# An adaptive-norm block on eight cores: second adapter product in float32r parts on 128 rows, front tiles decoded two to three blocks later

**Trace summary.** One profiled execution on the slowest core, in us unless ns is written; L12 is line 12 of the kernel. 1 busy time (PEld: TensorE's weight loads), 2 busy tenths in 40 slices (PEclk: granted clock), 3 DMA queues, 4 the chain that ended last, 5 costly groups with the idle time before them and its releaser, 6 DMA issues.

```text
span 786.3 us, 8189 instructions; the slowest of 8 cores (774.2 to 786.3 us)
## 1 busy us (share of the span) xinstructions
PE 703.1 (89%) x2960; PEld 530.8 (67%) x2960; DVE 519.9 (66%) x816; ACT 491.2 (62%) x426; POOL 36.1 (5%) x89
## 2 busy tenths in 40 slices
PE   1798999934758999999999999699999979999998
PEld 1385888823636655565555458588888858888876
DVE  4484968964435699999999976705556665656522
ACT  1012743509101778878877878379999999999500
POOL 0210200000000000000000000200000000000000
PEclk9999999976957999999999999899999999999999
DMA  8898998691483876796576336555352657344001
GB/s 250 295 294 277 323 271 252 200 306 59 126 161 134 225 208 179 201 262 171 170 216 237 138 135 213 168 190 161 139 163 84 199 190 261 121 180 126 1 1 53
DMA packets 58600, 144.26 MB, mean 183 GB/s; under 512 B 6616, under 2 KB 30232, under 8 KB 55592
## 3 DMA queue, kind: packets, MB, share of 16 engines
q1 hardware_dynamic: 50848, 115.89, 48.0%
q0 software_dynamic: 7712, 27.86, 11.5%
HBM read 121.97 MB, written 21.76 MB: 183 GB/s over the span
## 4 chain that ended last, share of the span: by engine, by line
PE 54%; ACT 13%; DVE 13%; DMA 12%; issue 4%; SPq 4%; DVEq 0%; POOL 0%; ACTq 0%; POOLq 0%
PE ps L1280 15%; ACT decs_sb L664 12%; PE ps L1350 9%; PE ps L1365 6%; DMA cods_sb<-dcodes_d 5%; PE ps L1230 4%; PE ps L1257 3%; PE ps L1314 3%; PE ps L1260 2%; DMA wm_sb<-wmod_d 2%; PE ps L1132 2%; DMA wkv_sb<-wkv_d 2%; PE ps L1224 2%; DVE decs_sb L796 2%; DMA xtok_sb<-x_d 2%
## 5 line engine op out<-in xcount | busy, mean ns | idle before, releaser
L664 ACT ACTIVATE decs_sb<-decs_sb,cuts_sb 128x3072 f32<-128x3072 f32 (+2 forms) x170 | 326.1, 1926 | 3.7 <-ACT decs_sb L664 0.4
L1350 PE MATMUL ps<-h_sb,gu_ring_sb 128*128 128x256 f32 (+1 forms) x672 | 151.9, 379 | 0.0
L1350 PEld LDWEIGHTS ps<-h_sb,gu_ring_sb 128*128 128x128 f32 (+1 forms) x672 | 125.9, 187 | 19.2 <-issue 0.3
L753 ACT ACTIVATE pt_sb<-ps 128x512 f32<-128x512 f32 x136 | 80.1, 600 | 38.9 <-PE ps L1257 27.6
L793 DVE TENSOR_SCALAR cods_sb<-cods_sb 128x1024 f32<-128x1024 int32 (+3 forms) x36 | 40.1, 1118 | 89.3 <-ACT decs_sb L664 89.3
L664 ACT ACTIVATE decs_sb<-cods_sb,cuts_sb 128x3072 f32<-128x3072 int32 (+3 forms) x34 | 65.0, 1918 | 28.2 <-DMA cods_sb<-dcodes_d 28.2
L1149 PE MATMUL ps<-xt_sb,wkc_sb 128*128 128x256 f32 x256 | 60.1, 391 | 24.8 <-DVE raw_sb L873 23.9
L1280 PE MATMUL ps<-pt_sb,v_all_sb 128*65 128x512 f32 (+1 forms) x160 | 81.5, 593 | 0.2 <-ACT o_sb_sb L742 0.2
L1365 PE MATMUL ps<-x_sb,d_ring_sb 128*128 128x256 f32 (+1 forms) x352 | 81.2, 384 | 0.0
L796 DVE SCALAR_TENSOR_TENSOR decs_sb<-cods_sb,decs_sb 128x1024 f32<-128x1024 f32 (+3 forms) x36 | 74.7, 2079 | 1.7
L1365 PEld LDWEIGHTS ps<-x_sb,d_ring_sb 128*128 128x128 f32 (+1 forms) x352 | 68.2, 194 | 10.3
(11 more groups left out here) (171 smaller groups left out, 832.0 us busy)
## 6 DMA issues: line engine op xcount, KB each, us to landing
wm_sb<-wmod_d POOLq DMA_DIRECT2D x40, 512.0 KB, 12.8
stash<-decs_sb SPq DMA_DIRECT2D x24, 512.0 KB, 7.3
cods_sb<-gcodes_d SPq DMA_DIRECT2D x21, 512.0 KB, 7.0
cods_sb<-ucodes_d SPq DMA_DIRECT2D x21, 512.0 KB, 6.7
cods_sb<-dcodes_d SPq DMA_DIRECT2D x21, 512.0 KB, 8.4
xt_sb<-xt_d SPq DMA_DIRECT2D x8, 1024.0 KB, 16.3
xtok_sb<-x_d SPq DMA_DIRECT2D x8, 1024.0 KB, 8.2
gu_ring_sb<-stash SPq DMA_DIRECT2D x16, 512.0 KB, 8.3
```

Of the source, the lines that this page charges most:

```text
L664: ins = act.activation(decs[0:rows, b:b + count, 0:cols], source[0:rows, b:b + count, 0:cols], ACT.Prelu, scale=scale, bias=cuts[0:rows, i ...
L753: act.activation(pt[at % PT_RING][:], st_ps[at % ST_BANKS], ACT.Exp, scale=SCALE).then_inc(p_ready, 1)
L1350: last = pe.matmul(out, w[:, k * n:(k + 1) * n], h2[:, k, :], start=(k == 0), stop=False)
```

**Old kernel.**

| | before |
|---|---|
| measured, median of three | 792.69 us (786.93 to 882.64) |
| the profiled execution | 788.11 us, span 786.3 us |
| cores | 774.2 to 786.3 us, granted clock 0.924 to 0.958 |
| PE busy | 703.1 us (89%) |
| VectorE busy | 519.9 us (66%) |
| ScalarE busy | 491.2 us (62%) |
| GpSimd busy | 36.1 us (5%) |
| DMA | 144.26 MB, mean 183 GB/s |

**Reference program.**

```python
mod = (silu(c) @ wmod).reshape(1, 6, 1, -1)          # c: 1 x 1024, wmod: 1024 x 6144
sa, ca, ga, sb, cb, gb = (mod[:, i] for i in range(6))
ga, gb = (clamp of ga and gb away from zero: sign times max(|.|, 0.25))
h = layernorm(x) * (1 + ca) + sa                     # x: 1 x 2048 x 1024
x = x + ga * attention(h, Wq, Wk, Wv, Wo)            # 32 heads of 32, 8 key heads, rotary, causal
h = layernorm(x) * (1 + cb) + sb
# feed-forward: 4-bit weights, 2752 hidden features, adapters of rank 16
Wg, Wu, Wd = (NF4[codes] * absmax per 64, transposed)
y1 = h @ Wg + h @ g_lora_a @ g_lora_b
y2 = h @ Wu + h @ u_lora_a @ u_lora_b
x3 = relu(y1) * y2
x = x + gb * (x3 @ Wd + x3 @ d_lora_a @ d_lora_b)
```

**Change tried.** The adapter product of gate and up was a float32 product on 128 rows, of which 32 hold data. Now the rank-32 rows stand on the partitions four times. `lora_b` is rounded to float32r on all 128 rows, and the lower 64 of the 128 rows, by number the second half, hold what the rounding left over; `z` is split likewise, with its rest on the second and fourth quarter. One float32r product then sums all four pairs of parts. GpSimd loads `lora_b` (four transfers a step), rounds and subtracts it, into two buffers; in steps 8 to 11 it also starts a load of a late modulation tile, after a wait until VectorE has summed the tile that had the buffer. `lora_a` is held four times side by side, so that the first product gives `z` on 128 rows.

In the front the three units of tile 0 are decoded by VectorE behind block 4 and no longer behind block 3, those of tile 1 behind block 7 and no longer behind block 5; ScalarE makes the six passes of tile 1 in blocks 4 and 5 (3 and 4 before) and those of tile 2 behind all blocks (5 and 6 before).

```diff
-UNITS_IN_BLOCK = (0, 0, 0, 3, 0, 3, 0, 0)
-LINES_OF_BLOCK = {1: (0, 0), 2: (0, 1), 3: (1, 0), 4: (1, 1), 5: (2, 0), 6: (2, 1)}
+UNITS_IN_BLOCK = (0, 0, 0, 0, 3, 0, 0, 3)
+LINES_OF_BLOCK = {1: (0, 0), 2: (0, 1), 4: (1, 0), 5: (1, 1)}
...
-                    sp.dma_start(lora_b[i % RING][0:LORA_ROWS, :, 0:width(f)], lora_b_d[:, :, f * P:f * P + width(f)]).then_inc(lora_b_in[i % RING], DMA)
...
-                load_mods(range(MODS_BEFORE_X1, len(MOD_TILES)))
+                load_mods(range(MODS_BEFORE_X1, MODS_BEFORE_X1 + MOD_RING))
+                copies = P // LORA_ROWS
+
+                def load_lora(i):
+                    f = FEED[i]
+                    for copy in range(copies):
+                        pool.dma_start(lora_b[copy * LORA_ROWS:(copy + 1) * LORA_ROWS, :, 0:width(f)],
+                                       lora_b_d[:, :, f * P:f * P + width(f)]).then_inc(lora_b_in, DMA)
+
+                load_lora(0)
+                for i, f in enumerate(FEED):
+                    parts, w = b_parts[i % 2], width(f)
+                    pool.wait_ge(lora_b_in, copies * DMA * (i + 1))
+                    if i >= 2:
+                        pool.wait_ge(up_done, i - 1)
+                    pool.tensor_copy(parts[:, :, 0:w], lora_b[:, :, 0:w]).then_inc(b_rounded, 1)
+                    pool.wait_ge(b_rounded, i + 1)
+                    pool.tensor_tensor(parts[P // 2:P, :, 0:w], lora_b[P // 2:P, :, 0:w], parts[P // 2:P, :, 0:w].bitcast(F32), ALU.subtract)\
+                        .then_inc(b_split, 1)
+                    if i + 1 < NF:
+                        pool.wait_ge(b_split, i + 1)
+                        load_lora(i + 1)
+                    late = MODS_BEFORE_X1 + MOD_RING + i - FIRST_LATE_MOD - 2
+                    if MODS_BEFORE_X1 + MOD_RING <= late < len(MOD_TILES):
+                        load_mods((late,))
...
+                tile_lines(units_of_block[-1] // 3, range(LINES))
                 copy_q(LATE_Q)
...
-                act.activation(z[0:LORA_ROWS, :], z_ps[0:LORA_ROWS, :], ACT.Copy, scale=1 / SIGNED).then_inc(z_copied, 1)
+                act.activation(z[:], z_ps, ACT.Copy, scale=1 / SIGNED).then_inc(z_rounded, 1)
+                act.wait_ge(z_rounded, 1)
+                act.activation(z_parts[:], z[:], ACT.Copy).then_inc(z_rounded, 1)
...
+                dve.wait_ge(z_rounded, 2)
+                for at in (LORA_ROWS, 3 * LORA_ROWS):
+                    rows = slice(at, at + LORA_ROWS)
+                    last = dve.tensor_tensor(z_parts[rows, :], z[rows, :], z_parts[rows, :].bitcast(F32), ALU.subtract)
+                last.then_inc(z_copied, 1)
                 decode(3 * STASHED + DN, 2)
...
                         if u == G:
-                            pe.wait_ge(lora_b_in[i % RING], DMA * (i // RING + 1))
-                        last = pe.matmul(out, lora_b[i % RING][:, u, 0:n], z[:], start=False, stop=True)
+                            pe.wait_ge(b_split, i + 1)
+                        last = pe.matmul(out, b_parts[i % 2][:, u, 0:n], z_parts[:], start=False, stop=True)
                     last.then_inc(up_done, 1)
```

More of the change, by code:

```diff
@@ L272, in adaln_block @@
         cuts, eps = sb("cuts", [P, LINES]), sb("eps", [P, 1])
-        lora_a = sb("lora_a", [P, KD * LORA_ROWS + FULL - LORA_ROWS])
+        lora_a = sb("lora_a", [P, KD, P])
         dlora_a = sb("dlora_a", [P, NF * R + FULL - R])
@@ L327, in adaln_block @@
             z = sb("z", [P, OWN], on=st)
-            lora_b = [sb(f"lora_b{b}", [P, 2, P], on=st) for b in range(RING)]
+            z_parts = sb("z_parts", [P, OWN], F32R, on=st)
+            lora_b = sb("lora_b", [P, 2, P], on=st)
+            b_parts = [sb(f"b_parts{b}", [P, 2, P], F32R, on=st) for b in range(2)]
             dlora_b = sb("dlora_b", [P, D], on=st)
-            used = 2 * RING * D + 2 * KD * OWN + 6 * OWN + RING * 2 * P + D
+            used = 2 * RING * D + 2 * KD * OWN + 6 * OWN + OWN + 3 * 2 * P + D
             sb("gap3", [P, GROUP_BUFS * group_cols + PT_RING * HALF + KD * OWN - used], on=st)
@@ L369, in adaln_block @@
                              "p_used", "o_copied", "rec_step", "wo_in"))
+        b_rounded, b_split, z_rounded = sem("b_rounded"), sem("b_split"), sem("z_rounded")
         zeroed, o_free, wo_used, late_wo_in = sem("zeroed"), sem("o_free"), sem("wo_used"), [sem(f"late_wo_in{k}") for k in range(KD - WO_RING)]
@@ L376, in adaln_block @@
         gu_in, d_in = [sem(f"gu_in{b}") for b in range(2 * RING)], [sem(f"d_in{b}") for b in range(D_RING)]
-        lora_b_in = [sem(f"lora_b_in{b}") for b in range(RING)]
+        lora_b_in = sem("lora_b_in")
         def stores_before(n):
@@ L621, in _ @@
                 load_mods(range(2 * KD, 2 * KD + MOD_RING))
-                pool.memset(lora_a[:, KD * LORA_ROWS:], 0.0)
                 pool.memset(dlora_a[:, (NF - 1) * R:], 0.0).then_inc(zeroed, 1)
-                pool.dma_start(lora_a[:, 0:KD * LORA_ROWS], lora_a_d.rearrange("p k r -> p (k r)")).then_inc(lora_in, DMA)
+                for copy in range(P // LORA_ROWS):
+                    pool.dma_start(lora_a[:, :, copy * LORA_ROWS:(copy + 1) * LORA_ROWS], lora_a_d).then_inc(lora_in, DMA)
                 pool.dma_start(dlora_a[:, 0:(NF - 1) * R], dlora_a_d.rearrange("p f r -> p (f r)")).then_inc(lora_in, DMA)
@@ L638, in _ @@
                 pool.wait_ge(o_done, KD // 2)
-                for b in range(RING):
-                    pool.memset(lora_b[b][:], 0.0)
                 pool.memset(z[:], 0.0)
                 pool.memset(dlora_b[:], 0.0).then_inc(zeroed, 1)
-                load_mods(range(MODS_BEFORE_X1, len(MOD_TILES)))
+                load_mods(range(MODS_BEFORE_X1, MODS_BEFORE_X1 + MOD_RING))
[21 more added lines that the diff above has]
+                        load_mods((late,))
             @block.scalar
@@ L1367, in down @@
                     last.then_inc(d_used, 1)
-                pe.wait_ge(lora_in, 3 * DMA)
+                pe.wait_ge(lora_in, 6 * DMA)
                 for u in (G, U):
@@ L1374, in _ @@
                     pe.wait_ge(h2_ready, k + 1)
-                    last = pe.matmul(z_ps[0:FULL, :], lora_a[:, k * LORA_ROWS:k * LORA_ROWS + FULL], h2[:, k, :], start=(k == 0), stop=(k == KD - 1))
+                    last = pe.matmul(z_ps, lora_a[:, k, :], h2[:, k, :], start=(k == 0), stop=(k == KD - 1))
                     pe.matmul(halves[G], gu_ring[G][:, k * P:(k + 1) * P], h2[:, k, :], start=(k == 0), stop=False, skip_group_check=True)
@@ L1380, in _ @@
                 last.then_inc(gu_used, 2)
-                pe.wait_ge(lora_b_in[0], DMA)
+                pe.wait_ge(b_split, 1)
                 pe.wait_ge(z_copied, 1)
                 for u in (G, U):
-                    last = pe.matmul(halves[u], lora_b[0][:, u, 0:P], z[:], start=False, stop=True, skip_group_check=True)
+                    last = pe.matmul(halves[u], b_parts[0][:, u, 0:P], z_parts[:], start=False, stop=True, skip_group_check=True)
                 last.then_inc(up_done, 1)
```

**Outcome.** Faster: a run takes 1.3% less time than it did.

The changed kernel takes 778.76 us (median of four runs, 778.24 to 779.87) where the kernel before takes 790.47 (median of four, 786.93 to 882.64); the ratio is 0.9868 with a 95% interval of 0.982 to 0.9917. The profiled execution took 779.87 us.

The account below looks back on a forecast made before the run. A chain through VectorE, behind ScalarE's wait, bounds the front; ScalarE's passes pace the feed-forward up to step 9. 788.1 - 16 (front) - 1.3 (feed-forward) = 771 us, called 772 for GpSimd's unmeasured lengths, range 763 to 783.

Parts of the forecast that it names:

- 1.3 us from the feed-forward: Feed-forward: twenty shorter adapter products save 6.2 us, a GpSimd wait at step 11 loses 4.9, net gain 1.3 us.
- The main cause: Front: ScalarE's 24.25 us wait for tile 2's codes holds block 7's square root, VectorE stands 15.13 us; the wait goes.
- The decode of tile 1 as part of the gain: Front: tile 1's decode, about 8.7 us with clamp and scalings, leaves VectorE's chain, running while keys are stored and reloaded.
- The size of the front's term: Front: at most 24 us could go; 16 us taken, with block 7's keys still waiting for tokens.
- The failed step: Front: keys of block 7 begin at an estimated 175 us instead of 188; 16 us taken as gain.
- The new limit of the front: End of front: block 7's keys wait for their tokens, which share the queue with tile 2's codes and stash, until about 175 us.
- The adapter product's price: Feed-forward: a 256-column product falls from 0.43 us in float32 to about 0.12 in float32r, 0.31 less each.
- The wait on GpSimd: Feed-forward step 11: rounding waits for VectorE's modulation sum; the down product starts at about 653, not 648.1, 4.9 us lost.
- The step that missed: Feed-forward: the GpSimd wait was priced for the adapter of step 11, 4.9 us lost.
- GpSimd beside VectorE: Feed-forward: GpSimd's two passes, with four transfers a step, outlast a step or slow VectorE, 1.5 us lost in each.
- The rival of the prediction: Feed-forward: GpSimd's passes too slow, 33 us lost over 22 steps, time about 804 us; chance of slower 0.04.

**Why the prediction was right in its result, and which of its steps missed.**

The kernel went from 790.47 to 778.76 us, ratio 0.9868. The prediction was 772 us with a range of 763 to 783; it gave the way and held the time. It gave a chance of 0.53 to a gain of over 2% and 0.43 to one within 2%, where the measured 1.3% lies. It foresaw 16 us from the front and 1.3 us from the feed-forward, 17.3 together, and the range was wide enough to hold the 10 to 12 us that came. In the front the first score of attention came 12.1 us earlier on the profiled slowest core (225.01 to 212.92 us). In the feed-forward no difference can be seen: the mean of eight cores was 277.8, 277.1 and 277.5 us in three profiles with the float32 product, and 279.2, 277.4 and 276.4 us in three with the new one.

**The main cause: right.** The kernel became faster because ScalarE's six decoding passes of tile 2 no longer stand ahead of a small square root that the front needs. Before, ScalarE stood 24.25 us in its queue before tile 2's codes and only then made the square root of block 7; VectorE waited 15.13 us for that, TensorE 23.89 us for VectorE, on core 0. Moving only these six passes behind the blocks, with VectorE's decodes and the adapter product as before, gave a ratio of 0.9893 (0.9869 to 0.9917), which is the change's gain within the uncertainty. The float32r product alone gave 1.0036 (0.9988 to 1.0084).

**The decode of tile 1 as part of the gain: not shown.** The prediction counted about 8.7 us of VectorE's decode as time that leaves the chain. With only ScalarE's passes moved and that decode still ahead of the last keys, TensorE made queries and keys back to back on a core whose granted clock was 0.81. Once ScalarE's wait is gone, VectorE has slack there: its copy that these keys wait for ended at 178.0 us, 3 us before TensorE came to them. On cores at 0.96 to 1.00 attention started at 204.3 to 210.8 us without this move and at 199.2 to 206.3 us with it, one profile each, so it may give about 5 us there; in the measured time it does not stand out from the uncertainty.

**The size of the front's term: missed, 10.6 us for 16.** The failed step reads the front off a core whose granted clock was 1.00 between 100 and 160 us. In the profiles here a core is in the front mostly at 1.00 or at 0.81 of full speed (60 of 64 cores between 100 and 130 us), and which one changes from run to run, before and after alike. At 0.81 sixteen key products take 8.40 us where they take 6.91. Before, this hardly mattered: cores at 0.81 spent the wait working. One of them (core 4) before the change, TensorE timeline:

```profile
163.83 8.58 PE L1149 MATMUL ps<-xt_sb,wkc_sb 128*128 128x256 f32 x32
172.23 0.71 PE L1125 MATMUL ps<-ident_sb,r_c_sb 128*128 128x128 f32 x4
172.76 8.58 PE L1185 MATMUL ps<-h_sb,wq_sb 128*128 128x256 f32 x32
189.01 10.94 PE L1149 MATMUL ps<-xt_sb,wkc_sb 128*128 128x256 f32 x32 [7.67 <-DVE raw_sb L873]
```

It had 7.67 us to lose, not 23.89, and reached attention at 223.6 us all the same. The wait cost it more than its length: from 185 to 190 us, while TensorE mostly stood, the granted clock read 0.50, the lower of its two levels (1.2 GHz), and the keys behind it took 10.94 us where the earlier ones took 8.58. Both go with the change, 7.7 and 2.4 us. After the change six of eight cores ran at 0.81, five of them reached the score stage at 212.7 to 213.6 us and one at 211.9; the two at 1.00 did so at 202.7 and 209.5 us. Like compared with like, the start of attention moved by 10.6 us on cores at 0.81 (mean 223.5 to 212.9) and by 15.5 us on those at 0.94 to 1.00 (mean 221.6 to 206.1): the 16 us were about right for the kind of core they were read from. The metric takes the slowest, so the gain is that of the cores at 0.81. The 12.1 us of core 0 compare a core at 1.00 before with one at 0.81 after. The same stretch of one core after the change, at 1.00 (core 4):

```profile
167.13 9.04 PE L1181 MATMUL ps<-xt_sb,wkc_sb 128*128 128x256 f32 x32 [9.65 <-DMA xt_sb<-xt_d]
...
202.72 1.19 PE L1256 MATMUL ps<-ks_sb,qs_sb 96*128 96x512 f32 x2 [12.29 <-DMA qs_sb<-qh_scratch]
```

**The new limit of the front: named, and it is there.** The prediction said that the keys of block 7 would then wait for their tokens, at about 175 us. At 1.00 they do, here at 167.1 us after 9.65 us of waiting, and at 173.9 us on the other such core. At 0.81 TensorE arrives at 181.7 us and does not wait; but with 7 of 8 value products of block 4 left out a core at 0.81 waited 5.89 us for that load and began at 180.0 us. Load and TensorE are level, so less work on TensorE alone gained nothing.

**The adapter product's price: right.** The float32 product, two records of together 0.43 us, became one float32r record. The chain of waits of the changed kernel shows it between gate and up:

```profile
707.39 3.45 PE ps L1382 x16
710.85 0.12 PE ps L1386
710.96 3.45 PE ps L1382 x16
```

It is 0.12 us, as the prediction took from the score products of attention.

**The wait on GpSimd: right in its cause, a little small in its size.** The prediction said that GpSimd rounds the adapter of step 11 only after VectorE has summed a modulation tile, and that this takes back 4.9 of the 6.2 us that shorter products save from there on. TensorE of core 0 stood 1.17, 5.94 and 4.46 us before the adapter products of steps 9, 10 and 11, and 1.79 and 1.17 us in steps 12 and 15. The step that missed is that only step 11 was priced: the wait at step 10 was left out of the sum. Part of these waits only takes the place of a wait for VectorE. From step 8 on TensorE of core 0 stood 14.5 us in all; with the modulation loads three steps later it stood 7.3 us, of which 6.41 in one wait for VectorE's `x3`; before the change it stood 5.7 us, all for `x3`. With the loads later the feed-forward lasts 273.4 us and the kernel takes 772.81 us (ratio 0.9789, 0.9748 to 0.9831). Beside the 277.1 to 277.8 us with the float32 product, the shorter product is so worth about 4 us of the feed-forward. Beside the 276.4 to 279.2 us with the loads where the change has them, the wait that came with it takes back 3 to 6 us.

**GpSimd beside VectorE: feared, and small.** The rival of the prediction was that GpSimd's passes would be too slow, with 804 us. On core 0, of 21 roundings of full width 19 took 0.40 to 1.48 us and two 3.42 and 3.48. GpSimd and VectorE of the changed kernel, timeline:

```profile
683.37 3.42 POOL L658 CAST b_parts_sb<-lora_b_sb 128x256 fp32r<-128x256 f32 x1 [8.38 <-DMA lora_b_sb<-lora_b_d]
...
696.42 0.40 POOL L658 CAST b_parts_sb<-lora_b_sb 128x256 fp32r<-128x256 f32 x1 [5.51 <-DMA lora_b_sb<-lora_b_d]
```

```profile
683.17 3.36 DVE L823 SCALAR_TENSOR_TENSOR decs_sb<-cods_sb,decs_sb 128x3072 f32<-128x3072 f32 x1
```

The same rounding takes 0.40 us alone and 3.42 us when it begins during VectorE's combination of two operands, and it ends 0.26 us after that. So does the one of 3.48 us (648.79 us, beside a combination from 648.65 to 652.01). TensorE waited 1.17 us for GpSimd in that step, whose rounding began late also by its transfer. The Trainium skill, "GPSIMD Engine Reference", Key points, says that GpSimd shares its SBUF interfaces with VectorE and contends with instructions that have two SBUF inputs; this row agrees.

**What to carry to other kernels.**

A wait in an in-order queue holds everything behind it: look in the program for what stands behind the long wait (here a tiny square root), and move the waiting work, not the work that it feeds. When one engine is given a second duty, check each wait in its loop against the time at which its first duty is needed; moving four loads by three steps was worth about as much here as the shorter product (3 to 6 us and 4 us). For an eight-core kernel read the term of a sum from the core that will set the end, at its clock: a slack that is 24 us on one core can be 8 us on another. And a wait of TensorE can cost more than its length, when the work behind it runs at the lower clock: 10.94 us for keys that take 8.58.

**What the runs showed of the hardware that was not expected.**

Between 100 and 160 us, with all eight cores busy, a core was granted 1.00 or 0.81 of full speed for the whole stretch in most cases (46 of 64 in eight profiles; the others, at 0.93 to 0.97, dipped for a part). Before the change the cores of die 1 all had 0.81; after it cores 0 to 3, 6 and 7 had 0.81 and cores 4 and 5, on the same die as 6 and 7, had 1.00. In all eight profiles the cores at 0.81 came in whole pairs (0 and 1, 2 and 3, 4 and 5, 6 and 7). Both kernels leave this level with attention: from 225 to 455 us all cores stand at 0.95 to 0.99. The Trainium skill, "TensorE: Matmul & The Clock Gate", Seeing it yourself, names such a state, 13/16 of 2.4 GHz, and says that it takes a whole die; the value agrees with the 0.81 in these rows, but here cores of one die differed, and the measurement decides.
